# Row sums of an attention kernel: two chunks added by accumulating DMA transfers in place of GpSimd and TensorE

**Profiler page.** The page is one execution under the profiler, slowest core; times in us unless marked ns, Lnnn a source line. Parts: engine busy times, 40 slices in busy tenths (PEclk is TensorE's granted clock), DMA queues, the critical chain, the costliest instruction groups (busy, mean ns, idle before and its releaser), DMA issues. The chain is left out here.

```text
span 3268.6 us, 57485 instructions
## 1 busy us (share of the span) xinstructions
PE 3106.9 (95%) x16048; PEld 2007.7 (61%) x16048; DVE 2185.5 (67%) x3728; ACT 1555.7 (48%) x2955; POOL 1782.6 (55%) x1355
## 2 busy tenths in 40 slices
PE   6999999789999999999999999999984999999998
PEld 5888888545554555445455554454533888888887
DVE  4544454387777777777777777777724677777775
ACT  2222222146666666666566666666652334433442
POOL 0000000059988898889888988898972122222220
PEclk8999999879999999999999999999996999999999
DMA  5555555423231313131313132323203232233221
GB/s 182 206 205 205 193 205 179 155 70 102 67 92 58 100 56 101 56 102 56 101 56 102 56 93 65 96 62 88 70 12 102 77 103 83 71 103 103 78 76 52
DMA packets 212988, 330.23 MB, mean 101 GB/s; under 512 B 43137, under 2 KB 78025, under 8 KB 212873
## 3 DMA queue, kind: packets, MB, share of 16 engines
q1 hardware_dynamic: 212872, 329.07, 32.2%
HBM read 209.20 MB, written 118.10 MB: 100 GB/s over the span
## 5 line engine op out<-in xcount | busy, mean ns | idle before, releaser
L717 DVE TENSOR_REDUCE b_neg_part<-b_m 128x1 f32<-128x512 f32 x2048 | 1256.2, 679 | 455.3 <-PE b_m L608 455.1
L657 POOL TENSOR_TENSOR b_acc<-b_acc,b_prob 128x512 f32<-128x512 f32 x1024 | 1274.3, 1280 | 4.8 <-ACT b_prob L698 4.8
L698 ACT ACTIVATE b_prob<-b_score 128x512 f32<-128x512 f32 x2048 | 1049.0, 623 | 401.4 <-PE b_score L572 367.8
L572 PE MATMUL b_score<-b_q_stack,b_k_stack 99*128 99x512 f32 x2048 | 859.4, 421 | 37.1 <-ACT b_prob L698 30.6
L608 PE MATMUL b_m<-b_k_stack,b_q_stack 97*128 97x512 f32 x2048 | 839.0, 414 | 21.5 <-DMA b_k_stack<-mask_rows 21.3
L572 PEld LDWEIGHTS b_score<-b_q_stack,b_k_stack 99*128 99x128 f32 x2048 | 389.3, 190 | 422.7 <-issue 221.6
L584 PE MATMUL b_out<-b_prob,b_v_in 128*32 128x512 f32 x4096 | 514.6, 622 | 1.2 <-ACT b_prob L698 1.2
L608 PEld LDWEIGHTS b_m<-b_k_stack,b_q_stack 97*128 97x128 f32 x2048 | 397.5, 194 | 121.0 <-DVE b_neg_part L717 44.4
L657 POOL TENSOR_TENSOR b_acc<-b_prob 128x512 f32<-128x512 f32 x256 | 322.6, 1280 | 213.2 <-ACT b_prob L698 213.2
L271 POOL TENSOR_TENSOR a_rstd<-a_variance,a_power 128x4 f32<-128x4 f32 x16 | 16.2, 1011 | 520.4 <-DVE a_variance L321 520.4
L584 PEld LDWEIGHTS b_out<-b_prob,b_v_in 128*32 128x32 f32 x4096 | 109.5, 112 | 253.3 <-issue 183.3
(11 more groups left out here) (85 smaller groups left out, 2838.8 us busy)
## 6 DMA issues: line engine op xcount, KB each, us to landing
b_q_stack<-q_half SPq DMA_DIRECT2D x384, 128.0 KB
b_k_stack<-k_half SPq DMA_DIRECT2D x384, 128.0 KB
q_half<-a_q_out SPq DMA_DIRECT2D x32, 1024.0 KB, 6.1
k_half<-a_k_out SPq DMA_DIRECT2D x32, 1024.0 KB, 5.4
a_x_in<-in_x_dram SPq DMA_DIRECT2D x16, 1024.0 KB, 7.9
a_c_in<-in_ctx_dram SPq DMA_DIRECT2D x16, 1024.0 KB, 5.7
v_rows<-a_v_out SPq DMA_DIRECT2D x64, 256.0 KB, 2.9
b_v_in<-v_rows SPq DMA_DIRECT2D x32, 512.0 KB, 4.3
```

The costliest lines, as they stand in the source:

```text
L572: nc.tensor.matmul(place_bank(n, u)[:], k_stack[p][:, h, kc * P:(kc + 1) * P], q_stack[p][:, r % 2, h, :], start=True, stop=True).then_inc ...
L657: nc.gpsimd.tensor_tensor(total[:, h, :], prob[0][:, h, :] if kc == 1 else total[:, h, :], prob[kc][:, h, :], ALU.add).then_inc(pool_added, 1)
L698: nc.scalar.activation(prob[kc][:, h, :], place_bank(n, u)[:], ACT.Exp).then_inc(read_out, 1)
L717: nc.vector.tensor_reduce(neg_part[odd][:, j, col:col + 1], bank[:], mybir.AxisListType.X, ALU.max, negate=True).then_inc(m_free, 1)
```

**Timings so far.**

| | before |
|---|---|
| median of 3 runs | 3270.36 us (3266.55 to 3271.11) |
| the profiled execution, its own time | 3270.64 us |
| its span in the trace | 3268.6 us |
| granted TensorE clock, mean | 0.966 |
| TensorE busy over the span | 3106.9 us (95%) |
| VectorE | 2185.5 us (67%) |
| GpSimd | 1782.6 us (55%) |
| ScalarE | 1555.7 us (48%) |

**Reference program.**

```python
x = x + xattn(layernorm(x), ctx_1024, mask, Wq, Wk, Wv, Wo)
x = x + ffn(layernorm(x), W_r, W_k, W_v, mu_r, mu_k)

def xattn(q_in, mem, mask, Wq, Wk, Wv, Wo):   # B = 8, L = 1024, D = 512, 16 heads of 32
    q, k, v = (split_heads(a @ W.T) for a, W in ((q_in, Wq), (mem, Wk), (mem, Wv)))
    scores = jnp.einsum('bhqd,bhkd->bhqk', q, k) / jnp.sqrt(32.0)
    scores = jnp.where(mask, scores, -jnp.inf)
    attn = jax.nn.softmax(scores, axis=-1)      # needs the row maximum and the row sum
    return merge_heads(jnp.einsum('bhqk,bhkd->bhqd', attn, v)) @ Wo.T
```

**Modification.** Of the eight chunks, GpSimd now adds five (0 to 4) into `acc`. Chunks 5 and 6 are added to `acc` by two DMA transfers, issued from GpSimd with an accumulating addition: the first when GpSimd's adds of the half are done, the second in the half that follows, after GpSimd's first four adds there and after the first transfer has landed. TensorE sums `acc` and chunk 7, seven units later than before (ScalarE reads the sums ahead of unit 28, before ahead of unit 21). ScalarE waits for the transfers before it overwrites chunks 5 and 6. The two partial maxima of a query row are stored side by side, and one `tensor_reduce` joins and negates them, where before they were stored negated and joined by a minimum of two operands.

```diff
--- before.py
+++ after.py
@@ -387,11 +387,12 @@
         TURN = TILES - AHEAD + 5
         ENTRIES = TILES + 1
         PER = U // 4
-        GATHER_AT = 5
-        SUM_STEP = 2
+        GATHER_AT = 4
+        SUM_STEP = 3
         BEFORE_SUMS = SUM_STEP * PER + GATHER_AT
         PLACES = U + 1
-        ADDED = 6
+        ADDED = 5
+        JOINED = 2
         A = HG * (ADDED - 1)
         RAW_AT = GATHER_AT + 1
         COMBINE = TILES - AHEAD + 1
@@ -404,7 +405,7 @@
         v_in = [sb(f"v_in{p}", [P, KC, P]) for p in range(2)]
         prob = [sb(f"prob{k}", [P, HG, BLK]) for k in range(KC)]
         acc = [sb(f"acc{p}", [P, HG, BLK]) for p in range(2)]
-        neg_part = [sb(f"neg_part{p}", [P, NB, COLS]) for p in range(2)]
+        part_max = [sb(f"part_max{p}", [P, COLS, NB]) for p in range(2)]
         neg_max = sb("neg_max", [P, COLS])
         max_half = [sb(f"max_half{s}", [COLS, P], F32R) for s in range(2)]
         ones_block = sb("ones_block", [P, DH])
@@ -429,6 +430,8 @@
         read_out = sem("read_out")
         gathered = sem("gathered")
         pool_added = sem("pool_added")
+        joined = [sem(f"joined{s}") for s in range(JOINED)]
+        join_ready = sem("join_ready")
         sums_moved = sem("sums_moved")
         inverse_made = sem("inverse_made")
         inverse_stored = sem("inverse_stored")
@@ -587,9 +590,9 @@
                 last.then_inc(gathered, 1)
 
             def make_sums(n, odd):
-                pe.wait_ge(pool_added, (n + 1) * A)
+                pe.wait_ge(joined[JOINED - 1], (n + 1) * 16)
                 pe.wait_ge(read_out, sums_place(n) - (RING - 1))
-                parts = [acc[odd]] + prob[ADDED:]
+                parts = [acc[odd]] + prob[ADDED + JOINED:]
                 for k, part in enumerate(parts):
                     for h in range(HG):
                         last = nc.tensor.matmul(sums_bank(n)[h * DH:(h + 1) * DH, :], ones_block[:], part[:, h, :],
@@ -644,20 +647,34 @@
             ones.then_inc(ones_made, 1)
             nc.gpsimd.memset(ones_block[:], 1.0).then_inc(block_made, 1)
 
+            def join(n, odd, s):
+
+                if s == 0:
+                    pool.wait_ge(pool_added, n * A + A)
+                else:
+                    pool.wait_ge(joined[s - 1], n * 16 + 16)
+                pool.wait_ge(read_out, place(n, (ADDED + s + 1) * HG - 1) + 1)
+                pool.sem_inc(join_ready, 1)
+                nc.gpsimd.dma_start(acc[odd][:], prob[ADDED + s][:], accum_op=ALU.add).then_inc(joined[s], 16)
+
             def half(i, r):
                 n = i * 4 + r
                 if not early(n, 2):
                     pool.wait_ge(scored, sums_place(n - 2) + 1)
                 total = acc[r % 2]
                 for kc in range(1, ADDED):
+                    if kc == 2 and not early(n, 1):
+                        join(n - 1, (r + 1) % 2, 1)
                     for h in range(HG):
                         pool.wait_ge(read_out, place(n, kc * HG + h) + 1)
                         if kc > 1:
                             pool.wait_ge(pool_added, n * A + (HG * (kc - 2) + h + 1))
                         nc.gpsimd.tensor_tensor(total[:, h, :], prob[0][:, h, :] if kc == 1 else total[:, h, :],
                                                 prob[kc][:, h, :], ALU.add).then_inc(pool_added, 1)
+                join(n, r % 2, 0)
 
             halves(pool, half)
+            join(NH - 1, 1, 1)
 
         @block.scalar
         def _(act):
@@ -694,6 +711,8 @@
                         act.wait_ge(gathered, n * 4 + (kc // 2 - 3))
                         if kc < ADDED:
                             act.wait_ge(pool_added, n * A + (HG * max(kc, 1) - A))
+                        elif kc < ADDED + JOINED:
+                            act.wait_ge(joined[kc - ADDED], n * 16)
                     act.wait_ge(scored, place(n, u) + 1)
                     nc.scalar.activation(prob[kc][:, h, :], place_bank(n, u)[:], ACT.Exp).then_inc(read_out, 1)
                     if u == RAW_AT and not early(n, 1):
@@ -714,8 +733,8 @@
                 dve.wait_ge(m_filled, count + 1)
                 if kind == "tile":
                     col, j = k // NB, k % NB
-                    nc.vector.tensor_reduce(neg_part[odd][:, j, col:col + 1], bank[:], mybir.AxisListType.X, ALU.max,
-                                            negate=True).then_inc(m_free, 1)
+                    nc.vector.tensor_reduce(part_max[odd][:, col, j:j + 1], bank[:], mybir.AxisListType.X, ALU.max
+                                            ).then_inc(m_free, 1)
                 else:
                     dve.wait_ge(max_high, n + (ahead + 1))
                     nc.vector.tensor_tensor(max_half[1][:], bank[0:COLS, 0:P], max_half[0][:].bitcast(F32), ALU.subtract
@@ -723,7 +742,7 @@
 
             def combine(odd, count):
                 dve.wait_ge(m_free, count)
-                nc.vector.tensor_tensor(neg_max[:], neg_part[odd][:, 0, :], neg_part[odd][:, 1, :], ALU.min
+                nc.vector.tensor_reduce(neg_max[:], part_max[odd][:], mybir.AxisListType.X, ALU.max, negate=True
                                         ).then_inc(neg_made, 1)
 
             def invert(n):
```

**Effect.**

| | before | after |
|---|---|---|
| median | 3270.74 us (4 runs, 3266.55 to 3280.83) | 3307.96 us (4 runs, 3305.2 to 3309.9) |
| span of the profiled execution | 3268.6 us | 3308.1 us |
| granted TensorE clock, mean | 0.966 | 0.964 |

The account below looks back on a forecast made before the run. The prediction took TensorE to bound the attention stage, busy 390.31 of 400 us. From 3270 us it took 63 for the shorter row sums and gave some microseconds back to waits: 3214 us, range 3195 to 3290.

Parts of the forecast that it names:

- 0.98 us a half: Row sums on TensorE, attention stage: two parts instead of three take 0.98 us off every half, 63 us in all.
- GpSimd's relief: GpSimd in each half: loses four adds of 1.28 us, 5.1 of its 25 us; ScalarE's 10.2 us wait may go.
- some microseconds given back to waits: Last term of the sum: 3270 - 63, less a few microseconds lost to unspecified waits, giving 3214 us.
- their own deadline: Second transfer, each half: starts near 8.5 us, ScalarE wants the chunk free near 20.7 us, so 12 us are there.
- The price: Accumulating transfers on the DMA queues: 3.6 us each at 292 GB/s, up to 11 us if the destination counts as three passes.
- way to a slower kernel: Transfers meet load bursts, land late; ScalarE then TensorE stand about 2 us per half, 128 us: 3335 us; slower 0.24.
- The join of the maxima: Joining the two partial maxima of a row: cost stays about equal, on an engine with slack.

**Why the prediction was wrong.**

The main cause: the two accumulating transfers of each half, 1.05 MB each, take time of the DMA engines from the loads of the next heads, and TensorE, the bound of the stage, stands still until those land: 42.9 us for head loads and 15.3 us for the maxima in the attention stage, where before the change it waited for no DMA between 700 and 2,380 us. With the same kernel and the transfers cut to a sixteenth of their bytes the time fell from 3308 to 3197 us; with full transfers and the head loads cut to an eighth it fell to 3208 us. Either side of the collision removed gives back 100 to 111 us, and the change as a whole lost 37 (18 to 27 by later runs of the kernel before). That what the two share is the DMA engines, and not another part of the way into SBUF, rests on the engines' share of 0.94 to 0.96 in the halves where they meet; no run separates the two.

- That TensorE bounds the stage and gains from a part of the sums less was right. The size was a little off: 0.98 us a half was taken as a third of the group's busy time, which contains the end of the pipeline of every group once more. By the start times it is 0.85 us, and in halves without a wait of the kernel before with one part left out 0.88; that kernel ran at 3223 us, against 3271 to 3286 for the kernel before. So some 54 us were to be had where 63 were forecast. In a half without a wait the changed kernel itself kept 0.64 us (25.77 us for 26.41), 41 us over 64 halves; why not more is open.
- Without the collision the kernel came near the forecast of 3214 us (3197 and 3208 us), but in part by luck: the sums explain 41 to 54 us of the 63 to 74 gained on 3271. In four halves that follow each other, the granted clock was full in both of these runs, where before the change it fell to 0.95 in one half of four. How GpSimd's relief, the one-operand maximum and the moved steps share in that was not taken apart.
- The step that failed is the term "some microseconds given back to waits" in the sum. It tested the transfers against their own deadline, 12 us until ScalarE overwrites the chunk, and that was met: a transfer lands 8.0 us after its issue (6.9 to 9.6 between 1,200 and 1,600 us), and ScalarE waited for them 1.5 us in the whole stage. It did not test the other transfers on the same engines against theirs. Between 640 and 2,380 us TensorE was busy for this long, before, after, and with small transfers, in this order:

```profile
640.00:2380.00 1740.00, 1691.92 (x9494) 872.70 (x9494) 1305.27 (x2219) 1068.13 (x2166) 1540.77 (x1237) 0.97 0.27 79
```

```profile
640.00:2380.00 1740.00, 1643.34 (x8818) 854.18 (x8817) 1245.38 (x2178) 1064.47 (x2125) 1309.57 (x1093) 0.96 0.68 150
```

```profile
640.00:2380.00 1740.00, 1697.22 (x9311) 873.44 (x9311) 1277.39 (x2245) 1112.55 (x2248) 1382.43 (x1152) 0.98 0.32 85
```

  TensorE stands idle there for 48, 97 and 43 us of the 1,740. Of the waits after the change, between 700 and 2,380 us, these are for DMAs:

```profile
PE b_m L611 <- DMA b_k_stack<-mask_rows: 42.9, 32, 2.3
...
PE b_score L575 <- DMA b_q_stack<-b_max_half: 15.3, 12, 2.1
```

  The head loads make 42.9 us and the maxima 15.3, 58 in all. The granted clock, 0.96 against 0.98 with small transfers, is worth about 35 us of 1,740, a rough estimate from these two rows (the means of the whole executions, 0.964 and 0.973, give 30 us). In one half after the change two stops of 1.78 and 1.51 us were followed by 3 us at a granted clock of 0.50, 1.2 instead of 2.4 GHz, with matmuls of 0.63 us for 0.40. Together that is most of the 111 us; the rest was not assigned.
- The price was bounded well: 3.6 to 11 us of all engines for a transfer were allowed, and it takes 5.1 to 5.5 (39.3% of 400 us for 31 transfers where they met few loads, 38.4% for 28 in the changed kernel). But the bound was never added to the traffic of the same half. In one half with loads after the change (1242.65 to 1270.46) the engines were at 0.96 of its 27.81 us, 0.58 for the plain traffic (q1) and 0.38 for the two transfers (q0):

```profile
q1 hardware_dynamic: 2197, 3.98, 57.8%
q0 software_dynamic: 287, 2.09, 38.3%
```

  The mean share of 0.26 before the change hid that the loads come in every second half alone; the slices of the DMA share had shown it, and that was used only for the way to a slower kernel.
- That way to a slower kernel (the transfers meet the loads, land late, and hold up ScalarE and then TensorE for 2 us in every half) named the right collision, with the wrong waiter: TensorE stood still, for the loads and the maxima. Its price of 128 us is near the 111 measured by luck, since the waits made 58 us, 0.9 us a half, and the clock much of the rest.
- The order in which the sync queue issues the loads is the rival that does not explain the result by itself: with small transfers the head loads are issued as late as in the changed kernel, 3.5 us ahead of GpSimd's first add instead of 6.4, and TensorE does not wait for them. With full transfers it is a condition all the same: three orders with earlier loads had almost no waits for them (0.3 us at most), but waits for the sums or the maxima, at 3315 to 3372 us.

The Trainium skill ("DMA: Bandwidth & Descriptors", Rules for kernel authors) says that spreading DMAs over issuing engines gives no bandwidth, since all run on the same 16 DMA engines and interleave. The trace agrees: beside the transfers issued from GpSimd, the sync queue's issue of three loads took 3.23 us instead of 1.43, and the loads landed late.

**What to carry to other kernels.**

A DMA that does an engine's work is paid for by the other DMAs: add its time on the engines to the traffic of the very stretch it runs in, not to the mean of the stage, and look for the transfer with the earliest deadline there, which need not be the new one. A group's busy time divided by its parts overstated what a part costs on the pipelined engine (0.98 us where leaving it out gave 0.88); the starts of the parts in the timeline came nearer (0.85). When both sides of a suspected collision can be made small one at a time, two runs show whether the loss needs both.

**What the runs showed of the hardware.**

An accumulating transfer from SBUF to SBUF took 1.3 to 1.44 times the engine time per byte of the plain traffic, by the times that the profile gives to the packets, not twice or three times. The Trainium skill ("Collectives: The Full Stack", The bandwidth ceiling: the fold count and why AG ≠ RS ≠ AR) explains the halved rate of a ring collective that adds by the two source reads of the add; here, with no collective, the loss is smaller, 201 GB/s against 266 in the same run and 290 before the change, though the plain traffic had other shapes and smaller packets.

The join of the maxima, which the prediction put at about equal, fell from a median of 586 ns to 176. The rows of that line in the attention stage (minimum, median and maximum in ns), before:

```profile
L726 DVE TENSOR_TENSOR b_neg_max<-b_neg_part x64: 174/586/12137, 659.7 to 2390.8; 128x16 f32<-128x16 f32 x64
```

and after:

```profile
L745 DVE TENSOR_REDUCE b_neg_max<-b_part_max x64: 174/176/186, 659.1 to 2423.0; 128x16 f32<-128x32 f32 x64
```

With one operand its duration is steady; with two it mostly took 0.58 to 0.60 us, and the one of 12.1 us (684.91 to 697.05) lies over ten adds of GpSimd that ran from 684.73 to 697.01. The Trainium skill ("SBUF — State Buffer", Who interferes with whom) says that a VectorE instruction with two SBUF inputs contends with a GpSimd instruction that reads SBUF, and that one with at most one, outside the two-port modes, does not; the two rows agree. VectorE had slack, and what the shorter join was worth was not measured.
